# A graph, attention and expert layer on one core: the tile loop written out, separate banks while the pipeline fills, and three moves in the order of the work

### What is the reference?

```python
edge_index = jnp.stack([src, dst])            # 21250 edges, sorted by dst; x is 1250 x 512
xn = _layernorm(x)
# gnn: h = layer_norm(xn) * gamma + beta; mean of h[src] over the edges of each dst
#      relu(mean @ W_l.T + b_l + h @ W_r.T) + xn
# mix: linear attention, 16 heads of 32: relu(q), relu(k); vk = sum over nodes of [v, 1] k^T
#      (q . vk)[:-1] / ((q . vk)[-1] + EPS) @ proj_weight.T + proj_bias
x = x + gnn(xn, edge_index) + mix(xn[None])[0]
# ffn: q = layer_norm(y @ Wq.T + bq), 8 heads of 256, each in two halves of 128
#      s0, s1 = normalised half . normalised keys (256 each); top 16 of each;
#      top 16 of the 16 x 16 sums; softmax; experts fi = ix0 + ix1 (0..510)
#      out = sum over heads and the 16 of gelu(y . down[fi]) * w * up[fi]
x = x + ffn(_layernorm(x)[None])[0]
```

### What was edited?

Iterations 1 to 5 are a Python loop, so that they are emitted one after another and the tile number is a constant in them; the inner loops over gather groups stay. In the filling stretch the projection goes to bank 4 and the denominators to bank 5, the sum of the next tile waits only for its bank to be emptied, and the projection of tile m - 1 is issued between the second and the remaining groups of tile m; ScalarE and VectorE follow that order, and VectorE builds one-hot matrices and weight means earlier. In every iteration GpSimd does the squares of head pair 2 ahead of the remaining gathers, TensorE does the remaining sum behind the scores of pair 3, ScalarE empties scores 3 before the sum, and VectorE applies the expert weights of tile p after head 2 and not head 3.

```diff
         def iterations(eng, prologue, iteration):
             prologue()
             iteration(0, None, 1, 2, 3, 4)
-            with eng.Fori(1, NT - 4) as i:
+            for i in range(1, NT - 4):
                 iteration(i, i - 1, i + 1, i + 2, i + 3, i + 4)
...
                 if p is not None:
                     index_sums(i)
+                if n is not None:
+                    squares(n, 2)
                 if m is not None:
                     gather_rest(m)
                 if n is not None:
-                    squares(n, 2)
                     squares(n, 3)
                     inverse_norms(n)
...
-            def denominators_out(m):
+            def denominators_out(m, bank=7):
                 act.wait_ge(den_ps, m + 1)
-                nc.scalar.activation(den, ps[:, 7, 0:4 * T].rearrange("p (g t) -> p g t", g=4), ACT.Copy,
+                nc.scalar.activation(den, ps[:, bank, 0:4 * T].rearrange("p (g t) -> p g t", g=4), ACT.Copy,
                                      bias=EPS_DEN).then_inc(den_out, 1)
 
-            def projection_out(m):
+            def projection_out(m, bank=7):
                 act.wait_ge(proj_ready, m + 1)
-                act.wait_ge(pin_ready, m + 2)
-                nc.scalar.activation(projS, ps[0:T, 7, :], ACT.Copy).then_inc(proj_out, 1)
+                act.wait_ge(x1_ready, m + 1)
+                nc.scalar.activation(projS, ps[0:T, bank, :], ACT.Copy).then_inc(proj_out, 1)
...
                 affine(n, 3)
+                scores_out(n, 3, cur)
                 if m is not None:
                     sums_out(m)
-                scores_out(n, 3, cur)
-                if m is not None:
                     denominators_out(m)
 
             def prologue():
                 for m in range(3):
+                    if m:
+                        projection_out(m - 1, 4)
                     sums_out(m)
-                    denominators_out(m)
-                    if m < 2:
-                        projection_out(m)
+                    denominators_out(m, 5)
...
+                onehots(1)
                 add_neighbours(0, need, done)
                 attend(0, need, done)
-                onehots(1)
+                onehots(2)
+                clear_steps(count[0])
+                count[0] = 0
+                means_of_weights()
                 sum_up(0, need, done)
                 clear_steps(count[0])
                 count[0] = 0
-                means_of_weights()
                 center_weights((0, 1))
                 add_neighbours(1, need, done)
                 attend(1, need, done)
                 norm_x1(0, True)
-                onehots(2)
+                center_weights((2, 3))
                 sum_up(1, need, done)
-                clear_steps(count[0])
-                count[0] = 0
-                center_weights((2, 3))
...
-                    if p is not None and h == 3:
+                    if p is not None and h == 2:
                         apply_weights(p)
...
-            def sum_first(m):
-                pe.wait_ge(mean_out, m + 1)
+            def sum_first(m, shared=True):
                 pe.wait_ge(agg_out, m + 1)
-                pe.wait_ge(proj_out, m + 1)
+                if shared:
+                    pe.wait_ge(proj_out, m + 1)
...
-            def project(m):
+            def project(m, bank=7):
                 pe.wait_ge(pin_ready, m + 2)
-                pe.wait_ge(den_out, m + 1)
+                pe.wait_ge(proj_out, m + 1)
                 for g in range(4):
-                    last = nc.tensor.matmul(ps[0:T, 7, :], pin[:, g, :], projT[:, g, :], start=(g == 0),
+                    last = nc.tensor.matmul(ps[0:T, bank, :], pin[:, g, :], projT[:, g, :], start=(g == 0),
                                             stop=(g == 3))
                 last.then_inc(proj_ready, 1)
 
-            def denominators(m):
+            def denominators(m, bank=7):
                 pe.wait_ge(q_loaded, m * 16 + 16)
-                pe.wait_ge(agg_out, m + 2)
+                if bank == 7:
+                    pe.wait_ge(agg_out, m + 2)
+                else:
+                    pe.wait_ge(den_out, m)
                 for g in range(4):
-                    last = nc.tensor.matmul(ps[:, 7, T * g:T * g + T], Kb[:, g, :], qm[:, g, :], start=True, stop=True)
+                    last = nc.tensor.matmul(ps[:, bank, T * g:T * g + T], Kb[:, g, :], qm[:, g, :], start=True, stop=True)
                 last.then_inc(den_ps, 1)
...
                 scores(n, 2)
                 query_norms(n, 2)
-                if m is not None:
-                    sum_rest(m)
                 transpose_queries(n, 3)
                 scores(n, 3)
                 if m is not None:
+                    sum_rest(m)
                     denominators(m)
                 query_norms(n, 3)
 
...
             def prologue():
                 pe.wait_ge(mixed_ready, 1)
                 for m in range(3):
+                    if m:
+                        pe.wait_ge(agg_out, m + 1)
                     open_columns()
-                    sum_first(m)
+                    sum_first(m, False)
                     sum_second(m)
+                    if m:
+                        project(m - 1, 4)
                     sum_rest(m)
-                    denominators(m)
-                    if m == 1:
-                        pe.wait_ge(bq_ready, 48)
-                        pe.wait_ge(up_loaded, 16)
-                    if m < 2:
-                        project(m)
+                    denominators(m, 5)
+                pe.wait_ge(bq_ready, 48)
+                pe.wait_ge(up_loaded, 16)
```

### What does the profiler show before the change?

How to read it: one execution, slowest core, us unless ns; L and a number is a source line. 1 busy time by engine, 2 the same in 40 slices (tenths; PEclk the granted TensorE clock), 3 DMA queues, 4 the chain that set the end, 5 groups by cost and what they waited for, 6 DMA issues and landing times.

```text
span 1192.1 us, 16318 instructions
## 1 busy us (share of the span) xinstructions
PE 944.4 (79%) x4725; PEld 586.7 (49%) x4726; DVE 780.3 (65%) x2684; ACT 318.4 (27%) x637; POOL 404.8 (34%) x482
## 2 busy tenths in 40 slices
PE   4899999856568899979779779779779979696506
PEld 1465656412124556547347347347346647565404
DVE  3543332214523947985975975975968979999991
ACT  1121212000003453242152152152152342525020
POOL 3111121044544265345345344345245441221000
PEclk9999999968779989888888888888888987878556
DMA  6621112385644042333223223223223320000000
GB/s 243 157 77 48 68 47 69 110 301 195 225 150 141 1 148 80 110 97 106 86 81 106 87 80 106 88 79 106 88 79 105 104 66 1 9 1 9 4 6 9
DMA packets 29955, 109.49 MB, mean 92 GB/s; under 512 B 4003, under 2 KB 7447, under 8 KB 28479
## 3 DMA queue, kind: packets, MB, share of 16 engines
q0 software_dynamic: 14400, 70.79, 18.8%
q1 hardware_dynamic: 14539, 37.18, 9.5%
q10 hardware_dynamic: 948, 0.79, 0.3%
HBM read 94.65 MB, written 14.08 MB: 91 GB/s over the span
## 4 chain that ended last, share of the span: by engine, by line
PE 49%; DVE 17%; issue 15%; POOL 7%; DMA 4%; ACT 3%; POOLq 2%; DVEq 2%; SPq 0%; ACTq 0%
PE ps L1113 10%; PE ps L1196 8%; PE ps L1241 6%; PE ps L1337 5%; POOL arena L375 4%; PE ps L1276 4%; DMA arena<-planes,islot 3%; PE ps L1345 3%; PE ps L1138 3%; PE ps L1224 2%; PE ps L1285 2%; DVE arena L854 2%; DVE arena L914 2%; DVE side L913 2%; DVE side L909 2%
## 5 line engine op out<-in xcount | busy, mean ns | idle before, releaser
L375 POOL DMA_INDIRECT arena<-planes,islot x180 | 200.7, 1115 | 130.3 <-PE ps L1196 69.4
L1196 PE MATMUL ps<-arena 128*128 128x512 bf16 x540 | 165.0, 457 | 0.0
L1241 PE MATMUL ps<-wbig,xnT 128*125 128x512 f32 x320 | 146.3, 600 | 5.5 <-ACT xnT L536 5.5
L1337 PE MATMUL ps<-arena 128*128 128x16 f16 (+1 forms) x1260 | 118.6, 243 | 19.3 <-issue 11.4
L1337 PEld LDWEIGHTS ps<-arena 128*128 128x128 f16 x1260 | 118.0, 231 | 24.8 <-issue 16.7
L411 POOL TENSOR_TENSOR side<-side 128x500 f32<-128x500 f32 x40 | 47.5, 1187 | 187.5 <-ACT side L557 187.0
L1276 PE MATMUL ps<-knT,side 128*125 128x256 f32 x320 | 79.7, 394 | 25.7 <-ACT side L557 25.7
L1241 PEld LDWEIGHTS ps<-wbig,xnT 128*125 128x125 f32 x320 | 58.9, 190 | 73.8 <-issue 69.5
L557 ACT ACTIVATE side<-ps,cols 128x250 f32<-128x250 f32 x80 | 40.4, 556 | 176.5 <-PE ps L1265 176.4
L332 POOL TENSOR_TENSOR rs<-rs,minus_half 125x2 f32<-125x2 f32 (+1 forms) x60 | 41.0, 683 | 130.6 <-DVE rs L702 108.6
L1276 PEld LDWEIGHTS ps<-knT,side 128*125 128x125 f32 x320 | 60.6, 195 | 42.0 <-ACT side L557 21.0
(11 more groups left out here) (219 smaller groups left out, 1604.8 us busy)
## 6 DMA issues: line engine op xcount, KB each, us to landing
wbig<-in_w_first SPq DMA_DIRECT2D x5, 1024.0 KB, 13.5
wbig<-in_w_ffn SPq DMA_DIRECT2D x5, 1024.0 KB, 13.7
planes<-arena SPq DMA_DIRECT2D x10, 375.0 KB
arena<-planes,islot POOLq DMA_INDIRECT x180, 4.6
R_kept<-arena SPq DMA_DIRECT2D x10, 250.0 KB
x_kept<-arena SPq DMA_DIRECT2D x10, 250.0 KB
q_kept<-arena SPq DMA_DIRECT2D x10, 250.0 KB
arena<-q_kept SPq DMA_DIRECT2D x10, 250.0 KB, 6.0
```

The lines of the kernel that those rows point to most:

```text
L375: nc.gpsimd.indirect_dma_start(rows[:, u, :], None, planes[:, :], bass.IndirectOffsetOnAxis(ap=islot[:, s, u:u + 1], axis=0)).then_inc(row ...
L1196: last = nc.tensor.matmul(ps[:, 7, :], d_ap, rows[:, u, D * j:D * j + D], start=False, stop=False, skip_group_check=True)
L1241: nc.tensor.matmul(ps[0:T, j % 2, :], yT[:, k, :], WqT[:, j, k, :], start=(k == 0), stop=False)
L1337: last = nc.tensor.matmul(ps[:, 5 + q // 32, 16 * (q % 32):16 * (q % 32) + 8 * a], Lh_flat[:, q::64], Hh[:, part, :, 0:a, q].rearrange("p ...
```

### How fast was the old version?

| | us |
|---|---|
| median of 3 runs | 1198.68 (1196.36 to 1199.05) |
| the profiled execution: time / span | 1193.93 / 1192.1 |
| first phase | 0 to about 235 |
| filling stretch: first one-hot matrices to first sort of scores | 236 to 380 |
| iteration 0 | about 380 to 476 |
| iterations 1 to 5, on VectorE | 476 to 912 |
| start of the one-hot matrices in iterations 2 and 5 | 564.0, 830.3: 88.7 apart per iteration |
| stretch 640 to 729 (89 us, one iteration): PE / DVE / ACT / POOL busy | 72.21 / 67.29 / 28.42 / 38.16, granted clock 0.83 |
| whole span: PE / DVE / ACT / POOL busy | 944.4 / 780.3 / 318.4 / 404.8 |

### What was expected?

TensorE, with 72 us of work per tile, was taken as the bound; 45 us (five tiles) + 5 (first and seventh tile) + 20 (filling stretch) = 70 us gained, so 1128 us, range 1100 to 1158.

### Faster or slower?

The kernel now needs 3.3% less time.

The changed kernel takes 1156.97 us (median; 1154.73 to 1161.9), against 1197.72 us for the kernel before: 0.9665 of its time, 95% interval 0.963 to 0.9701, 40.7 us less. 70 us less had been forecast.

A forecast was written before the change was run, and what follows sets the result against it.

The forecast's parts named there:

- The forecast of 7.3 us for each jump: Iterations 1 to 5, VectorE: writing the loop out cuts the gap before the next tile's comparisons from 9.37 to 2.06 us, four times.
- this wait: TensorE's 7.7 us for the applied weights: most of it goes with the jump's 7.3 us and weights applied one head earlier.
- The tile of 79 to 80 us: Steady stretch: one tile falls from 88.7 us to 79 to 80, 9 us times five tiles, 45 us.
- the stall behind the gathers: Each steady tile: waits of 6.8 us (TensorE, squares) and 7.2 us (VectorE, norms) are one stall and mostly go.
- The first and seventh tile were to give 5 us: Tiles beside the five in the loop: they have the stall but no jump, and give some 5 us together.
- The filling stretch was to give 20 us: Before the steady tiles: banks of their own end the gathers' standstill, 320.3 to 334 us, at two tiles, some 10 us each.
- The way to a slower kernel: Five tiles of straight code fetched by every engine, denser TensorE granted a lower clock: about 1205 us; slower given 0.04.
- the other 25 us of the forecast: Gains outside the five tiles: 5 us from the first and seventh tile and 20 us from the filling stretch.

### Why was the prediction right in its direction and too large by 30 us?

**The main cause: the jump back.** The loop over five tiles, on four engines, was the cost, and its removal the gain. Written out alone, with nothing else changed, the kernel took 1156.8 us against 1197.97 (ratio 0.9661, 0.9639 to 0.9683); put back alone in the changed kernel, it took 1182.88 us instead of 1157. With the loop VectorE stood idle 9.1 to 9.5 us ahead of the first comparisons of each of four tiles, behind nothing but its own stream of instructions, and with the iterations written out 1.8 to 1.9 us. The forecast of 7.3 us for each jump, read off the one boundary that was already written out, was met: 29.7 us for the four. The measured time lies 1 us inside the upper end of the forecast range, 1158 us: the loop carried the result there, and most of the other terms missed.

A jump as such is not dear: the inner loop over gather groups also jumps back, on the same engine, and shows at most 0.4 us of idle there. What is dear is that code is loaded again. In each of the four jumps VectorE's stream stands still twice, for 3.0 to 4.0 us, 6.7 to 7.1 us together, with no wait in it, and in each of the eight pauses one packet of 8192 bytes of the instruction queue q14 moves; with the loop put back in the changed kernel it is the same eight times over, and with the iterations written out the pauses are gone. Entering the same loop body without a jump, VectorE was idle 2.7 us, so the register work on a variable tile number is not the cost. The other engines jump in the same loop without such a pause: from the branch to the next instruction ScalarE takes 0.12 us (92 recorded instructions in its body), GpSimd 0.14 to 0.23 (143 to 145) and TensorE 0.06 (834), VectorE 3.1 to 4.0 (313, register and semaphore instructions counted). Length alone does not decide, then.

The page of the Trainium skill "Advanced Engine Details and Errata", section "ISA Cache", says that a sequencer other than that of TensorE holds 32 KB of code, in two lines of 256 instructions, and that of TensorE 128 KB. The trace agrees for the two short bodies and for TensorE's long one, which jump without a pause. VectorE's body of 313 recorded instructions is longer than one line and shorter than two, and it was loaded again all the same. No run varied its length, so from what length on this happens stays open.

**A gap is worth more than its length.** Written out alone, iterations 1 to 5 fell by 35.9 us, not 29.7. TensorE had waited 7.7 us in each for the weights that VectorE applies after the jump; that wait went, but for 0.8 us once, though they were still applied after head 3. The forecast gave this wait to the jump and to the earlier application together. Moving the application back to head 3 in the changed kernel cost nothing (1155.19 us): beside the new order the earlier application was worth 1.5 us in iterations 1 to 5, and in the last ones VectorE waited 4.6 us instead of 0.9 for TensorE, twice.

**The tile of 79 to 80 us was met, in part for a wrong reason.** It came out at 77.3 us (from 88.8), and the five tiles gave 48.9 us where 45 were forecast. But the step that the stall behind the gathers mostly goes, 6.8 us on TensorE and 7.2 on VectorE, missed: TensorE kept 6.4 us of it and VectorE 3.2 to 4.4. With the order within a tile put back the kernel took 1160.54 us, 3.6 more, and iterations 1 to 5 took 392.4 us instead of 386.4: beside the earlier weights the order is worth 1.2 us per tile. TensorE's 6.85 us for the squares became 6.37 us for ScalarE's scaled queries, which stand behind 10.2 us of unbroken work of that engine. GpSimd and ScalarE both came late at that point, and the forecast had looked at the one that the list of waits named.

The order and the earlier weights overlap in what they save. With the loop written out, iterations 1 to 5 took 399.4 us with neither, 392.4 with the earlier weights alone, 387.9 with the order alone and 386.4 with both; with both and the old filling stretch the kernel took 1147.27 us, 9.5 less than with neither (1156.8). So the moves within a tile are worth 9.5 us of the whole time, and putting back one at a time in the changed kernel (3.6 us more for the order, none for the weights) hides most of it.

**The first and seventh tile were to give 5 us; the first lost 3.9.** In the first, GpSimd has no index sums to do ahead of the last gathers. The kernel before began them at 438.1 us, 25.1 us after the tile began. Now GpSimd first waits 8.38 us for the queries whose squares it takes, and begins them at 452.9 us, 35.6 us after the tile began. The wait at the norms grew from 2.83 to 7.60 us. The seventh gained 3.0 us up to its norms, and what follows it lost 4.4, of which 3.4 are owed to the earlier weights, as the profile with the weights applied after head 3 shows (278.2 us from the seventh tile to the end, against 281.6). Profiles differ here, the one of the changed kernel included: the first tile took 63.6 to 65.0 us in three with the old order and 65.6 to 68.5 in five with the new one, so the new order costs it 2.7 us in the mean, and no profile shows a gain in it.

**The filling stretch was to give 20 us and lost 4 to 10.** This is the largest miss. The forecast let the gathers stand still from the end of one sum to the next, 320.3 to 334 us, while one bank was passed round. The sums did stand still, but of the gathers only a part: the first group of tile 2 had been fetched from 317.5 us on, and the next one waited 11.2 us. The sum of tile 1 did end 7 us earlier. But the change also put the one-hot matrices of tile 2 ahead of x1 of tile 0 on VectorE. They are kept in a ring of three, so the third of them waits for the last group of tile 1, until 313.9 us; then come 8.9 us of weight means, and x1 only at 324.1. ScalarE waited 18.7 us for it and GpSimd 16.9, and the gathers of tile 2 began at 331.5 us, 18 us after the sum of tile 1 had ended and 14 later than in the kernel before. With that one line moved behind x1, x1 came at 305.8 us, the gathers at 310.8, and the kernel took 1140.54 us, 16.4 us less; with the whole stretch as before it took 1147.27 us. So the separate banks, with the order that goes with them, are worth about 7 us when nothing holds them up (ratios 0.9521, 0.9485 to 0.9556, and 0.9577, 0.9544 to 0.961, whose intervals just touch), and the place of one line on VectorE cost 16. The forecast listed which waits the banks remove and did not follow VectorE through its new order.

**The way to a slower kernel was not taken.** The forecast saw it in longer code to fetch and a lower granted clock for a busier TensorE, at about 1205 us; if every one of five tiles were 3 us slower than before, that is 15 us, and the time about 1214, or 1189 with the other 25 us of the forecast kept. More code was fetched (the instruction queues q8 and q14 moved 0.90 MB instead of 0.74) and no idle grew from it, and TensorE, busier, was granted a higher clock in those iterations, 0.87 instead of 0.83, and not a lower one.

**The sum.** 45 + 5 + 20 = 70 us was forecast; the stretches gave 48.9 - 3.9 - 1.4 - 4.4 = 39.2 in the profiled executions. The one term that had a direct reading behind it, a gap beside the same boundary without a loop, held. Of the waits that were to go away, the one behind that gap went too; the stall at the squares and the still time of the filling stretch did not.

### What carries over to other kernels?

Look at the idle ahead of the first instruction after a long loop's jump, compare it with the same boundary written out, and write the loop out before any finer reordering: here it gave 41 us alone, and the moves within a tile 9.5 us more, which a misplaced line elsewhere took back. Where such an idle has no wait in it, look whether an instruction queue moves a packet inside it; here one did in every pause. Put parts of a change back in groups as well as one by one: two moves that save the same time each look worth little when only one is taken out. Where an instruction waits for one engine, look at what the engines beside it would let it do if that one were on time; a stall that two engines feed only changes its name when one is mended. Before moving a step ahead on an in-order engine, ask which buffer it will wait for, and who waits for what stood behind it.

### What did the runs show of the hardware?

The jump back of the outer loop held VectorE for about 7.5 us beyond the same boundary without it: 9.1 to 9.5 us of idle in the kernel before and 8.9 to 9.9 in the changed kernel with the loop, against 1.8 to 1.9 written out. The inner loop's jump showed at most 0.4 us of idle. Each jump of the outer loop holds two pauses of 3.0 to 4.0 us on VectorE, sixteen in the two kernels, and in every one of them one packet of 8192 bytes moved on the instruction queue q14. The same jump took 0.12 us on ScalarE, 0.14 to 0.23 on GpSimd and 0.06 on TensorE. Five iterations written out showed no such idle at any of their boundaries.

TensorE's granted clock over iterations 1 to 5 was higher where it had fewer gaps: 0.83 with 358 us busy of 435, 0.84 with 356 of 415, 0.86 with 352 of 399, 0.87 with 348 of 386, and 0.86 with 345 of 384 in two others.
